# A fused attention and feed-forward block: the output projection of two batches as three products of rounded parts

### What is the reference?

```python
def _L0_attn_ref(hidden_size, ...):              # 4 batches x 512 tokens x 512, 32 heads
    ...
    attn = jax.nn.softmax(scores, axis=-1)
    o = jnp.einsum('bhqk,bhkv->bhqv', attn, v)
    out = jnp.einsum('bhsv,Hv->bsH', o, Wo) + bo  # sums over the heads: one 128 -> 512 projection
    return out

x = x + _layernorm(_L0_attn_ref(_layernorm(x, axis=-1), ...), axis=-1)
x = x + _layernorm(_L0_ffn_ref(_layernorm(x, axis=-1), w1, w2, w3), axis=-1)   # silu(x w1) * (x w2), then w3
```

### Which lines change?

The projections of batches 2 and 3 (token tiles 8 to 15), made in the loop, become three products of fp32r parts. `wo` is split once, after feed-forward batch 0, into `wo_hi` (ACT) and `wo_lo` (DVE), which take over the place of `dq_in` with `o_lo`. In the loop, ACT writes the sum of heads rounded, as `o_hi` in the place of `o_now`, and DVE writes the rest, `o_lo`, in `heads_lo`. The projections of batches 0 and 1 stay as they are.

```diff
+    put(shared + 4 * 2 * H, [("o_hi", [P, S], F32R)])
+    put(shared + 4 * 15 * H, [("wo_hi", [P, H], F32R), ("wo_lo", [P, H], F32R), ("o_lo", [P, S], F32R)])
...
+            def project_split(b, t, o):
+
+                if t == 0:
+                    pe.wait_ge(wo_split, 1)
+                    pe.wait_ge(o_split, b - 1)
+                else:
+                    pe.wait_ge(y_done, TB * b + t)
+                at = slice(t * P, (t + 1) * P)
+                three(o, (m["o_hi"][:, at], m["o_lo"][:, at]), (m["wo_hi"][:, :], m["wo_lo"][:, :])).then_inc(y_psum, 1)
...
-                        project(b + 1, i - PROJECT_AT, bank(3))
+                        (project if first else project_split)(b + 1, i - PROJECT_AT, bank(3))
...
-                act.activation(m["o_now"][:, :], m["osum"][:, bass.ds(b * S, S)], ACT.Identity,
+                act.activation(m["o_now" if isinstance(b, int) and b < 2 else "o_hi"][:, :],
+                               m["osum"][:, bass.ds(b * S, S)], ACT.Identity,
                                bias=m["bv_sum"][:, 0:1]).then_inc(o_now_done, 1)
...
             batch(0, first=True)
+            act.wait_ge(wt_psum, 3 * FT)
+            split_hi(m["wo_hi"][:, :], m["wo"][:, :]).then_inc(wo_hi_done, 1)
             with act.Fori(1, B - 1) as b:
...
+            def heads_lo(b):
+                dve.wait_ge(o_now_done, b + 1)
+                dve.scalar_tensor_tensor(out=m["o_lo"][:, :], in0=m["osum"][:, bass.ds(b * S, S)],
+                                         scalar=m["bv_sum"][:, 0:1], in1=f32(m["o_hi"][:, :]), op0=ALU.add,
+                                         op1=ALU.subtract).then_inc(o_split, 1)
...
                     if i == 0 and not first:
                         normalise_down(b - 1)
                         finish(b - 1)
+                    if not first and not last and i == PROJECT_AT - 1:
+                        heads_lo(b + 1)
                     if not last:
                         if PROJECT_AT <= i < PROJECT_AT + TB:
                             attention_row(b + 1, i - PROJECT_AT, bank(3))
...
             batch(0, first=True)
+            dve.wait_ge(wo_hi_done, 1)
+            split_lo(m["wo_lo"][:, :], m["wo"][:, :], m["wo_hi"][:, :]).then_inc(wo_split, 1)
             with dve.Fori(1, B - 1) as b:
```

More of the change, by code:

```diff
@@ L247, in block_kernel @@
             sem(n) for n in ("late_loaded", "late_scaled", "late_level", "late_added", "late_done", "late_out"))
+        wo_hi_done, wo_split, o_split = (sem(n) for n in ("wo_hi_done", "wo_split", "o_split"))
         off_done, x1_shifted = sem("off_done"), sem("x1_shifted")
```

### Where does the old version spend its time?

One profiled execution on the slowest core, in us unless ns is written; L12 is line 12 of the kernel. 1 busy time (PEld: TensorE's weight loads), 2 busy tenths in 40 slices (PEclk: granted clock), 3 DMA queues, 4 the chain that ended last, 5 costly groups with the idle time before them and its releaser, 6 DMA issues.

```text
span 1511.9 us, 28047 instructions
## 1 busy us (share of the span) xinstructions
PE 1488.7 (98%) x7572; PEld 1085.8 (72%) x7572; DVE 1186.4 (78%) x3008; ACT 862.5 (57%) x1954; POOL 456.4 (30%) x584
## 2 busy tenths in 40 slices
PE   7989999999999999999999999999999999999997
PEld 6866676776766766767767666766668888878886
DVE  6788998999999989989999999999976653444413
ACT  4566676676776776766767676776743422222212
POOL 0033443443444434434434444544420000000000
PEclk9999999999999999999999999999999999999999
DMA  8733223233233233232334233232232210010000
GB/s 298 262 95 95 71 68 97 66 79 86 66 83 83 67 85 80 69 96 66 77 88 129 69 87 101 68 89 78 53 102 84 68 56 1 1 55 0 28 0 28
DMA packets 109961, 120.08 MB, mean 79 GB/s; under 512 B 36944, under 2 KB 79824, under 8 KB 109904
## 3 DMA queue, kind: packets, MB, share of 16 engines
q1 hardware_dynamic: 109616, 118.58, 27.9%
q10 hardware_dynamic: 288, 0.79, 0.2%
HBM read 97.30 MB, written 21.95 MB: 79 GB/s over the span
## 4 chain that ended last, share of the span: by engine, by line
PE 97%; DVE 2%; DMA 1%; ACT 0%; issue 0%; DVEq 0%
PE banks L431 17%; PE banks L433 16%; PE banks L432 16%; PE banks L534 15%; PE banks L520 14%; PE banks L543 4%; PE banks L509 2%; PE banks L512 2%; PE banks L511 2%; PE banks L513 2%; PE banks L510 2%; PE banks L452 1%; PE banks L565 1%; PE banks L555 1%; PE banks L442 0%; PE banks L573 0%
## 5 line engine op out<-in xcount | busy, mean ns | idle before, releaser
L838 ACT ACTIVATE prob_t<-banks 128x512 f32<-128x512 f32 x512 | 306.2, 598 | 202.3 <-PE banks L520 202.1
L882 ACT ACTIVATE prob<-banks,negmax 128x512 f32<-128x512 f32 x512 | 353.2, 690 | 85.3 <-DVE negmax L1344 49.6
L1344 DVE TENSOR_REDUCE negmax<-banks 128x1 f32<-128x512 f32 x512 | 348.9, 685 | 53.8 <-PE banks L433 49.6
L966 POOL TENSOR_TENSOR w_neg<-below,w_neg 128x256 f32<-128x256 f32 x384 | 320.3, 834 | 125.5 <-DVE w_pos L1083 96.1
L520 PE MATMUL banks<-ident,prob 128*128 128x128 f32 x2048 | 306.3, 272 | 1.8 <-ACT prob_t L838 1.8
L520 PEld LDWEIGHTS banks<-ident,prob 128*128 128x128 f32 x2048 | 254.2, 140 | 70.4 <-issue 2.4
L431 PE MATMUL banks<-kv_lo,qe_hi 128*128 (+1 forms) x512 | 252.3, 493 | 1.1 <-DVE qe_lo L1032 1.1
L534 PE MATMUL banks<-prob_t,c_now 128*64 128x512 f32 x1024 | 233.8, 598 | 0.5 <-ACT prob_t L838 0.3
L433 PE MATMUL banks<-kv_hi,qe_hi 128*128 (+1 forms) x512 | 200.9, 392 | 0.0
L432 PE MATMUL banks<-kv_hi,qe_lo 128*128 (+1 forms) x512 | 200.6, 392 | 0.0
L966 POOL TENSOR_TENSOR w_neg<-below,minus 128x256 f32<-128x256 f32 x64 | 47.3, 739 | 503.6 <-DVE above L1073 503.6
(11 more groups left out here) (144 smaller groups left out, 2201.2 us busy)
## 6 DMA issues: line engine op xcount, KB each, us to landing
m_now<-m_rows SPq DMA_DIRECT2D x64, 512.0 KB, 3.5
inv_sum<-inv_row SPq DMA_DIRECT2D x128, 128.0 KB, 3.0
m_rows<-m_st SPq DMA_DIRECT2D x16, 512.0 KB, 4.7
w_in<-w_ffn_dram SPq DMA_DIRECT2D x64, 128.0 KB, 2.8
c_now<-c_rows SPq DMA_DIRECT2D x64, 128.0 KB, 3.9
dq<-w_out SPq DMA_DIRECT2D x64, 128.0 KB, 2.5
dq_in<-dq SPq DMA_DIRECT2D x22, 256.0 KB, 2.8
wn_in<-wq_nope_dram SPq DMA_DIRECT2D x16, 256.0 KB, 3.4
```

Source lines behind the costliest of these rows:

```text
L838: act.activation(m["prob_t"][:, u, s, :, t * P:(t + 1) * P], bank(4 + tau % 2).rearrange("p (j q) -> p j q", j=TB), ACT.Copy).then_inc(pro ...
L882: act.activation(m["prob"][:, tau, :], bank(tau % 4), ACT.Exp, bias=m["negmax"][:, tau:tau + 1], accum_out=m["rowsum"][:, u, tau:tau + 1]) ...
L966: pool.tensor_tensor(m["w_neg"][:, :], m["below"][:, i, :], m["minus1"][:, :] if i == 0 else m["w_neg"][:, :], ALU.add).then_inc(pool_step, 1)
L1344: dve.tensor_reduce(m["negmax"][:, tau:tau + 1], bank(tau % 4), AX_X, ALU.max, negate=True).then_inc(max_done, 1)
```

### How long did it take before?

| what | before |
|---|---|
| time, median of 3 runs | 1514.03 us (1513.77 to 1514.17) |
| the profiled execution | 1513.71 us |
| its span | 1511.9 us |
| PE busy | 1488.7 us (98% of the span) |
| DVE busy | 1186.4 us (78%) |
| ACT busy | 862.5 us (57%) |
| chain of waits, share of the span | PE 97%, DVE 2%, DMA 1% |

### What was predicted before the run?

The prediction took PE to set the end where the change acts. Waits of 6.1 us in two passes, less 1.4 us saved by cheaper products, gave 4.7 us more: 1518.7 us, between 1517.4 and 1520.0.

### Did it help?

About level: a run takes 0.46% more time than it did.

| what | before | after |
|---|---|---|
| time, median of 6 runs | 1513.92 us (1513.57 to 1514.34) | 1520.41 us (1519.99 to 1521.76) |
| ratio to before, 95% interval | | 1.0046 (1.0036 to 1.0056) |
| the profiled execution, its span | 1513.71 us, 1511.9 us | 1519.99 us, 1518.2 us |
| PE busy | 1488.7 us | 1489.1 us |

The change makes the kernel 6.5 us slower. PE's busy time hardly moved, as its cheaper products and a stretch at half its clock nearly cancel in it; what came on top is time in which it stood still.

A forecast was written before the change was run, and what follows sets the result against it.

The forecast's parts named there:

- two terms that it had too small: In the loop passes: PE's wait for `o_lo`, 6.1 us in two passes, and the cheaper products' saving, 1.4 us.
- PE sets the end there and has no idle time to take up a wait: Around the second pass's first projection PE is busy for all of 20 us at clock 1.00, DVE at half that.
- `o_lo` is ready near 1332.5 and PE stands still for about 3.0 to 3.1 us: First projection of each loop pass: DVE takes `heads_lo` (about 0.7 us) only after `normalise_down` and `finish`; 6.1 us in two passes.
- Three rounded products save 0.18 us a tile, 1.4 in all: Loop projections: one fp32 costs about 0.86 us, three fp32r products 0.69; about 0.18 us saved on each of eight tiles.
- Nothing else was counted: The sum held only the two passes' waits and the eight tiles' saving: 6.1 - 1.4 = 4.7 us more.
- The split of `wo` costs nothing: Between batches: one 0.6 to 0.7 us operation on ACT, one on DVE, beside PE's products, counted as nothing.

### Why was the prediction right in its direction and wrong in its size?

Forecast were 1518.7 us and a range of 1517.4 to 1520.0; measured were 1520.41. It was right that the kernel becomes slower, and on the main reason. What put it outside its own range is a term that its sum did not have, PE's clock after a pause; two terms that it had too small nearly cancelled, by luck and not by its working.

Main cause of the outcome: DVE, which takes its work in order, makes `o_lo`, the low part of the sum of heads, only after it has normalised and added the previous batch's output rows. PE (TensorE) reaches the first projection of each loop pass before that and stands still for it, 3.04 us in each of the two passes by the view of waits. With that one DVE operation moved ahead of the normalising, and everything else of the change kept, the kernel took 1512.75 us, where the kernel before took 1513.81 on the same chip. So the wait and what hangs on it are the whole loss. With the operation between the normalising and the adding, the recorded wait was 0.63 us a pass and the time 1513.48.

Step by step:

- *PE sets the end there and has no idle time to take up a wait.* Right: with no slack, the blocks that wait account for the whole of the change in the trace (6.2 us by blocks, 6.2 by the span).
- *"`o_lo` is ready near 1332.5 and PE stands still for about 3.0 to 3.1 us", 6.1 in two passes.* The mechanism was right, the term too small: 3.3 us a pass, 6.6 in all. The DVE operation took 0.75 us, not 0.7; the first product started 0.15 us after its end (1335.04 to 1335.19); and in the first pass, at the full clock, the second product came 0.30 us later and not 0.23. The start after a wait was left out.
- *Three rounded products save 0.18 us a tile, 1.4 in all.* Too small as well: 0.23 a tile, 1.8 in all. The two starts beside the fp32 product were read, but not the eleven steps to the end of the block, which took 0.230 us each before and 0.227 after. The Trainium skill, "FP8 and Floating Point Precision", section "TensorE Precision Notes", has true fp32 as four passes through the array; the trace agrees, with 0.86 us for the fp32 product and 0.227 for a rounded one, a factor of 3.8.
- *Nothing else was counted.* This is the step that failed and the largest miss: from just before the end of the second wait the granted clock was 0.50, i.e. 1.2 GHz, for about 3.4 us, which made the seven products that started in it cost 1.4 us more. The prediction had taken the clock of 1.00 in the profile before as given, though that profile showed it only for a PE that never paused there; in its last microseconds, with PE done, the same profile has the clock at 0.50. With 13 spare products put into each wait, the clock stayed at 1.00 after both and the kernel took 1518.43 us, near the 1518.7 of a sum without a clock term. The Trainium skill, "TensorE: Matmul & The Clock Gate", section "What's actually happening", says that the throttled state is the default and that activity releases it. With that rule the traces agree as far as they go: every stretch at the low clock in the six recorded executions came in or just after a pause of PE or behind its last product, and none came with PE kept busy through the same wait; but not every pause brought one. That the pause is the cause is thus likely; what decides whether it acts is open.
- *The split of `wo` costs nothing.* Right as far as was seen: with the wait gone, the whole rest of the change, this split with it, gives 1.1 us less than before in the trace.

Together: 0.5 more in the waits, 0.4 more saved, 1.4 for the clock, 1.5 us over the forecast's 4.7: the trace's 6.2. The timed medians differ by 6.5.

Open: why the clock fell after one of two equal waits and not the other. In the kernel that waits but keeps the fp32 product it was also the second only. That it is a matter of the execution and not of the place is suggested by the attention part, which the change leaves alone: the pauses of 1.11 and 1.82 us near 90 us stand in all six recorded executions, and the clock fell behind them in three, one of them the changed kernel's, and not in the other three, one of them the kernel's before. Five runs of the kernel that keeps the fp32 product span 1520.4 to 1524.0 us; that the clock falls for different lengths from run to run would fit, but was not separated.

### What carries over to other kernels?

A cheaper product brings at most its own difference, here 0.23 us a tile; a new operand for it brings a new dependence, and what that costs is decided by the place that the producer has in its engine's order. Put the producer where its engine is still ahead of the consumer: here one operation moved up in the list turned 6.5 us of loss into about 1 us of gain, the latter clear in the trace only. And count a pause of an otherwise full TensorE at more than its length: add the start after it, and allow for a stretch at half the clock.

### What did the runs show of the hardware?

- Two waits of TensorE of 3.04 us each, in one execution: after the first the granted clock stayed at 1.00, toward the end of the second it fell to 0.50 and came back only 3.4 us later, with products running. In the kernel that waits but keeps the fp32 product it stayed low for nearly 7 us (1336 to 1342.8). Waits of 0.63 us brought no fall.
- Two waits of 1.11 and 1.82 us with about 1 us of products between them, the same in six executions, were followed by a clock of 0.50 for 3.4 us in three of them and by none in the other three.
- A product of 512 columns with rounded operands stepped at 0.227 us at a clock of 1.00 and at 0.427 us at 0.50 (1336.17 to 1336.60, 1337.03, 1337.45), so at the full clock it carries about 0.014 us beyond half of the slow step.
- After the fp32 product the rounded products stepped unevenly, at 0.230 us in the mean over eleven steps, before they settled at 0.227. That is not peculiar to fp32: the same came after the stretch at the low clock (1338.23 to 1340.09, eight steps, 0.23 us each) and after a short gap in the second pass of the kernel with the operation moved up (0.231 over eleven steps), while after the first wait of the changed kernel they stepped at 0.227 at once. Why is not known.
